# Four graph layers in one program: GpSimd masks the last layer's blocks, its seeds lie in PSUM halves, and the second layer has two accumulators and merged logits

**Profiler page.** The page is one execution under the profiler, slowest core; times in us unless marked ns, Lnnn a source line. Parts: engine busy times, 40 slices in busy tenths (PEclk is TensorE's granted clock), DMA queues, the critical chain, the costliest instruction groups (busy, mean ns, idle before and its releaser), DMA issues.

```text
span 1626.7 us, 24587 instructions
## 1 busy us (share of the span) xinstructions
PE 1521.0 (94%) x8502; PEld 580.1 (36%) x8502; DVE 1486.2 (91%) x2080; ACT 1011.7 (62%) x1224; POOL 868.3 (53%) x303
## 2 busy tenths in 40 slices
PE   8999999999999969999999999999999996888887
PEld 3444444444444422232323323232322322333333
DVE  5888888899999879899999999999999998999996
ACT  1000005999999855565565565555565559999995
POOL 0010011122111149999999999999999981111211
PEclk9999999999999979999999999999999997999999
DMA  9788788898888703222323222222232235676661
GB/s 391 261 278 283 276 285 292 309 344 331 325 322 334 293 30 105 79 105 78 105 79 104 81 102 84 99 79 104 79 104 79 104 110 221 265 270 264 264 264 45
DMA packets 43850, 310.09 MB, mean 191 GB/s; under 512 B 4993, under 2 KB 4994, under 8 KB 6658
## 3 DMA queue, kind: packets, MB, share of 16 engines
q1 hardware_dynamic: 39026, 273.91, 46.4%
q10 hardware_dynamic: 4752, 35.13, 5.3%
HBM read 273.37 MB, written 35.65 MB: 190 GB/s over the span
## 4 chain that ended last, share of the span: by engine, by line
PE 64%; DVE 17%; ACT 10%; issue 7%; DMA 1%; ACTq 1%; POOL 1%; DVEq 0%; SPq 0%
PE ps L410 15%; PE ps L624 12%; PE ps L581 12%; PE ps L594 11%; PE ps L675 5%; DVE ring L1371 3%; DVE work L1316 2%; ACT work L749 2%; DVE ring L1378 2%; PE ps L459 2%; DVE work L1187 2%; ACT work L743 2%; DVE work L1379 1%; DVE work L1192 1%; ACT work L753 1%
## 5 line engine op out<-in xcount | busy, mean ns | idle before, releaser
L361 POOL TENSOR_TENSOR work<-work,ring 128x1536 f32<-128x1536 f32 (+1 forms) x256 | 741.4, 2936 | 11.0 <-DVE work L1316 11.0
L1316 DVE SCALAR_TENSOR_TENSOR work<-ps,wn,ring 128x512 f32<-128x512 f32 x1024 | 678.4, 742 | 17.5 <-ACT ps L867 14.8
L581 PE MATMUL ps<-work,en 128*1 128x512 f32 x1024 | 265.8, 595 | 7.9 <-DVE work L1316 7.9
L624 PE MATMUL ps<-work,gat 128*32 128x512 f32 x1280 | 265.5, 593 | 4.7 <-POOL work L361 4.6
L594 PE MATMUL ps<-work,gat 128*32 128x512 f32 x512 | 262.5, 594 | 6.3 <-ACT work L914 6.3
L583 PE MATMUL ps<-work,wd_m 128*3 128x512 f32 x512 | 263.0, 595 | 0.0
L582 PE MATMUL ps<-work,wd_h 128*2 128x512 f32 x512 | 263.0, 595 | 0.0
L606 PE MATMUL ps<-ring,wd_a 128*3 128x512 f32 x512 | 262.3, 594 | 0.0
L624 PE MATMUL ps<-work,wp 128*32 128x512 f32 x512 | 261.7, 593 | 0.0
L675 PE MATMUL ps<-work,xt 128*128 128x512 f32 x512 | 228.5, 601 | 27.2 <-ACT work L966 25.4
L410 PE MATMUL ps<-ring,xb 128*128 128x512 f32 x512 | 228.9, 598 | 8.4 <-ACT agg L801 8.4
(11 more groups left out here) (207 smaller groups left out, 2895.9 us busy)
## 6 DMA issues: line engine op xcount, KB each, us to landing
ring<-in_adjT_dram SPq DMA_DIRECT2D x160, 1024.0 KB, 5.1
ring<-in_adj_dram SPq DMA_DIRECT2D x64, 1024.0 KB, 4.9
s_kept<-work ACTq DMA_DIRECT2D x32, 1024.0 KB, 5.7
work<-s_kept SPq DMA_DIRECT2D x32, 1024.0 KB, 4.8
out_dram<-stage SPq DMA_DIRECT2D x8, 256.0 KB, 5.3
xt<-in_x_T_dram ACTq DMA_DIRECT2D x1, 1536.0 KB, 8.0
xa<-in_x_nat_dram SPq DMA_DIRECT2D x1, 1024.0 KB, 12.7
wp<-in_wpack_dram SPq DMA_DIRECT2D x1, 704.0 KB, 15.2
```

The lines of the kernel that those rows point to most:

```text
L361: nc.gpsimd.tensor_tensor(tau2[:, nt % NTAU, 0:k, :], tau[:, nt % NTAU, 0:k, :], a.unsqueeze(1).broadcast_to([P, k, CH]), ALU.mult).then_i ...
L581: mm(bank[5][h * FO:h * FO + 1, :], en[:, nt, h:h + 1], tau[:, slot, h, :], **flags)
L624: last = mm(bank[4][h * FO:(h + 1) * FO, :], g, tau2[:, slot, h, :], **flags)
L1316: v.scalar_tensor_tensor(out=tau[:, nt % NTAU, h, :], in0=bank[h], scalar=wn[:, nt, h:h + 1], in1=a, op1=ALU.mult, op0=ALU.is_lt if h == M ...
```

**Starting point.**

| what | value |
|---|---|
| median of 3 runs | 1628.16 us (1627.64 to 1628.84) |
| profiled execution: its own time | 1628.5 us |
| profiled execution: span | 1626.7 us |
| granted TensorE clock, mean | 0.98 |
| busy, whole span | PE 1521.0, DVE 1486.2, ACT 1011.7, POOL 868.3 us |
| 325 to 570 us (layer 1 only) | of 245: PE 231.8, DVE 225.7, ACT 234.2, POOL 49.6 us |
| 1400 to 1626 us (layer 3 only) | of 226: PE 194.6, DVE 208.6, ACT 202.4, POOL 40.3 us |

**Reference program.**

```python
x = layernorm(x + relu((inv_deg * A_prime) @ x @ W.T + b))     # layer 0, A_prime = a*adj + (1-a) on the diagonal
msg = relu((adj @ x) @ W_msg.T + b_msg)                        # layer 1
x = layernorm(x + gru_cell(msg, x))
# layer 2: attention with 4 heads of 32
h = (x @ W2.T).reshape(n, 4, 32)
C = alpha_src[None] + alpha_dst[:, None]                       # the logits: sums of h * att
tau = adj.T * exp(max(0.2 * C, C))
x = layernorm(x + einsum(adj.T * tau / tau.sum(1), h) + bias)
# layer 3
h = x @ W3 + B
mask = (adj < 0.5) & ~eye
r = where(mask, adj, 1)
S = where(mask, exp(-(1/r - 1/mu)**2 / (2*sigma**2)), 0)
x = layernorm(x + S @ h)
```

**Patch.** In layer 3 the cut goes to GpSimd as two operations (compare into `gat`, multiply into the ring), from the end of layer 2 on. The seeds go into two PSUM halves of 1024 elements (banks 0 to 3) in place of the slots of `inv`; seed m waits, half by half, for refine m - 1. ScalarE's order has the seeds two blocks ahead in place of one. The diagonal part and the residual go from GpSimd to VectorE, in PSUM bank 7. The first chunk takes three stored blocks first. In layers 0 and 1 two copies by GpSimd are left out (the results are written in their place at once), layer 1 sums into bank 7 and bank 0 in turn, and its logits come from the same matmul as the head products. TensorE's loops over chunks are unrolled.

The core of the diff; `shift`, `acc`, `with_logits` are as named.

```diff
+def block_order(c):
+    return (1, 3, 5, 0, 2, 4, 6, 7) if isinstance(c, int) and c == 0 else tuple(range(NBLK))
+def multiplied(c, b):
+    return c * NBLK + block_order(c).index(b) + 1
...
+        def acc(c):
+            return bank[0] if c % 2 else bank[7]
+        def sum_bank(c):
+            return bank[4 + c % 2]
+        def seed_half(k):
+            return ps[:, 2 * k:2 * k + 2, :].rearrange("p a q -> p (a q)")
+        def fresh_half(m, k):
+            return ring[:, m % KEPT, 2 * k:2 * k + 2, :].rearrange("p t q -> p (t q)")
... GpSimd
-                nc.gpsimd.tensor_copy(xb[:, chunk(c)], stage[:, :]).then_inc(l0_x_kept, 1)
-                nc.gpsimd.tensor_copy(xt[:, chunk(c)], stageT[:, :]).then_inc(l1_xt_kept, 1)
-            def l3_rest(c, first=False):
...
+            def cut(m):
+                pool.wait_ge(blk_in[m % RING], 16 * (3 * NCH * NBLK // RING + m // RING + 1))
+                r = ring[:, m % RING, :, :].rearrange("p t q -> p (t q)")
+                kept = gat[:, m % 2 * BW:(m % 2 + 1) * BW]
+                nc.gpsimd.tensor_scalar(kept, r, CUTOFF, None, ALU.is_lt).then_inc(l3_mask, 1)
+                pool.wait_ge(l3_mask, m + 1)
+                nc.gpsimd.tensor_tensor(r, r, kept, ALU.mult).then_inc(l3_cut, 1)
+            pool.wait_ge(l2_mult, NCH * NT)
+            for m in range(FRESH):
+                cut(m)
... TensorE, layer 1
                 for t in range(TPC):
-                    last = mm(bank[2][:, t * 2 * HEADS:(t + 1) * 2 * HEADS], stageT[:, t * P:(t + 1) * P], ws[:, :], ...
-                for t in range(TPC):
-                    last = mm(bank[1][:, t * P:(t + 1) * P], stageT[:, t * P:(t + 1) * P], wp[:, W2T:W2T + F], ...
+                    last = mm(bank[1 + t // 2][:, t % 2 * wide:(t % 2 + 1) * wide],
+                              xt[:, c * CH + t * P:c * CH + (t + 1) * P], w2s, start=True, stop=True)
...
-                    if tail and b == 0:
-                        pe.wait_ge(l1_acc_taken, c)
-                    products(1, xb, c, b, l1_mult)
+                    products(acc(c), xb, b, l1_mult)
... TensorE, layer 3
+            def l3_chunk(c):
+                for b in block_order(c):
+                    l3_block(c, b)
+                    if b == 1:
+                        l3_transpose(c - 1)
... ScalarE, layer 1
                 kept_sense(c - 1, 2)
+                l1_relu(c - 1)
                 kept_seed(c, 0)
                 kept_store(c - 1, 2)
-                l1_relu(c - 1)
... ScalarE, layer 3
+            def seed(m):
+                act.wait_ge(l3_cut, m + 1)
+                for k in range(2):
+                    if m > 0:
+                        act.wait_ge(l3_inv, 2 * (m - 1) + k + 1)
+                    o.step(fn(seed_half(k), fresh_half(m, k), ACT.Ln, bias=tinyc))
+                    o.settle()
+                    fn(seed_half(k), seed_half(k), ACT.Exp, scale=-1.0).then_inc(l3_seed, 1)
...
+            def l3_chunk(c, begin=0):
+                for j in range(begin, KEPT):
+                    m = c * KEPT + j
+                    if m + 2 < FRESH:
+                        seed(m + 2)
+                    sense(m)
+                    if c > 0 and j == 0:
+                        l3_take(c - 1)
+                    if c > 0 and j == 2:
+                        l2_rstd_seed(c - 1, l3_var, l3_rseed)
... VectorE, layer 3
-            def cut(c, j):
...
+            def refine(m):
+                c, b = m // KEPT, 2 * (m % KEPT)
+                if c > 0:
+                    dve.wait_ge(l3_mult, multiplied(c - 1, b))
+                for k in range(2):
+                    r, y = fresh_half(m, k), seed_half(k)
+                    dve.wait_ge(l3_seed, 2 * m + k + 1)
+                    then(v.tensor_tensor(r, r, y, ALU.mult))
+                    v.scalar_tensor_tensor(out=inv[:, b, k * HALF_W:(k + 1) * HALF_W], in0=r, scalar=2.0, in1=y,
+                                           op0=ALU.subtract, op1=ALU.mult).then_inc(l3_inv, 1)
+            def l3_residual(c):
                 dve.wait_ge(l3_tr, c + 1)
+                for t in range(TPC):
+                    q = slice(t * P, (t + 1) * P)
+                    step(v.scalar_tensor_tensor(out=bank[7][:, q], in0=xt[:, c * CH + t * P:c * CH + (t + 1) * P],
+                                                scalar=sdg[:, c * TPC + t:c * TPC + t + 1], in1=bank[7][:, q],
+                                                op0=ALU.mult, op1=ALU.add))
+                o.settle()
+                dve.wait_ge(l2_x_kept, NCH)
+                then(v.tensor_tensor(bank[7], bank[7], xb[:, c * CH:(c + 1) * CH], ALU.add))
+                l2_variance(bank[7])
+                o.settle()
+                l2_aggregate(l3_var)
+            def l3_finish(c):
+                dve.wait_ge(l3_rseed, c + 1)
+                then(shift())
+                if c > 0:
                     dve.wait_ge(l3_stored, 16 * c)
+                normalise(bank[7], l3_norm)
...
+            for c in range(1, NCH):
+                for j in range(KEPT):
+                    refine(c * KEPT + j)
+                    if j == 2:
+                        l3_residual(c - 1)
+                    if j == 3:
+                        l3_finish(c - 1)
```

More of the change, by code:

```diff
@@ L41 @@
 ODD = NT // 2
+HALF_W = BW // 2
+FRESH = NCH * KEPT
 PER_L0, PER_L1, PER_L2, PER_L3 = 23, 21, 15, 18
@@ L118, in gnn_layers_kernel @@
         wd = sb("wd", [P, HEADS, P])
-        ws = sb("ws", [P, 2 * HEADS])
+        ws = wp[:, W2N:W2N + 2 * HEADS]
+        w2s = wp[:, W2T:W2T + F + 2 * HEADS]
         sc = sb("sc", [P, 8])
@@ L154, in gnn_layers_kernel @@
         neg_h = attd[:, :, :].rearrange("p h m -> p (h m)")
-        sel_n = wp[:, W2N:W2N + 2 * FO]
-        sel_d = wp[:, W2N + 2 * FO:W2N + 2 * FO + 2 * HEADS]
+        sel_n = wp[:, W2N + 2 * HEADS:W2N + 2 * HEADS + 2 * FO]
+        sel_d = wp[:, W2N + 2 * HEADS + 2 * FO:W2N + 4 * HEADS + 2 * FO]
         wd_h = sb("wd_h", [P, NT, 2])
@@ L299, in load_s @@
                     .then_inc(kp_in[b // 2], 16)
-            for j in range(RING):
+            for j in range(RING - 1):
                 sp.wait_ge(l2_mult, NCH * NT - (RING - 1 - j) * TPB)
@@ L305, in _ @@
                 sp.wait_ge(kp_out[j], 16 * NCH)
+            sp.wait_ge(l2_mult, NCH * NT - 2)
+            load_s(0, 1)
+            load_s(0, 5)
             sp.wait_ge(l2_mult, NCH * NT)
-            for b in range(1, NBLK, 2):
-                load_s(0, b)
+            load_s(0, 3)
+            load_r(0, RING - 1)
+            load_s(0, 7)
             def layer3(c):
@@ L404, in setup, with products @@
                 pe.wait_ge(s_ident, 2)
-            def products(layer, x, c, b, done):
+            def products(to, x, b, done):
                 for t in range(TPB):
                     jt = b * TPB + t
-                    last = mm(bank[0], x[:, jt * P:(jt + 1) * P], ring[:, b % RING, t, :],
+                    last = mm(to, x[:, jt * P:(jt + 1) * P], ring[:, b % RING, t, :],
                               start=(jt == 0), stop=(jt == NT - 1))
@@ L431, in l0_transpose @@
                 pe.wait_ge(l0_norm, c + 1)
-                transpose(bank[3], stage, l0_tr)
+                transpose(bank[3], xb[:, c * CH:(c + 1) * CH], l0_tr)
             def l0_chunk(c, tail, first_tail=False):
@@ L454, in _ @@
             l0_chunk(1, tail=True, first_tail=True)
-            with pe.Fori(2, NCH) as c:
+            for c in range(2, NCH):
                 l0_chunk(c, tail=True)
@@ L484, in l1_transpose @@
                 pe.wait_ge(l1_norm, c + 1)
-                transpose(bank[7], stage, l1_tr)
+                transpose(bank[6], stage, l1_tr)
             def l1_attend(c):
                 pe.wait_ge(l1_xt, c + 1)
+                wide = F + 2 * HEADS
                 for t in range(TPC):
-                    last = mm(bank[2][:, t * 2 * HEADS:(t + 1) * 2 * HEADS], stageT[:, t * P:(t + 1) * P], ws[:, :],
-                              start=True, stop=True)
-                for t in range(TPC):
-                    last = mm(bank[1][:, t * P:(t + 1) * P], stageT[:, t * P:(t + 1) * P], wp[:, W2T:W2T + F],
-                              start=True, stop=True)
+                    last = mm(bank[1 + t // 2][:, t % 2 * wide:(t % 2 + 1) * wide],
+                              xt[:, c * CH + t * P:c * CH + (t + 1) * P], w2s, start=True, stop=True)
                 last.then_inc(l1_g_ps, 1)
@@ L532, in _ @@
             pe.wait_ge(l1_npre, NCH)
-            pe.wait_ge(l1_xt_kept, 1)
+            pe.wait_ge(l1_xt, 1)
             for h in range(2):
@@ L656, in _ @@
             l2_num(NCH - 1, NT - 1, True)
[L657 to L660, removed]
             def l3_transpose(c):
                 pe.wait_ge(l3_acc_taken, c + 1)
[L665 to L678, removed]
-                        l3_transpose(c - 1)
+                if c > 0:
+                    pe.wait_ge(l3_norm, c)
@@ new lines, in l3_transpose, with l3_block @@
```

(186 more changed lines are left out.)

29 lines of the change are left out of this document (13 added, 16 removed).

**After the run.** Slower: a run takes 8.0% more time than it did.

| | before | after |
|---|---|---|
| median | 1627.9 us (1625.92 to 1628.84, 4 runs) | 1758.45 us (1757.44 to 1758.92, 4 runs) |
| ratio of after to before, 95% interval | | 1.0797 (1.0785 to 1.081) |
| span of the profiled execution | 1626.7 us | 1755.6 us |

A forecast was written before the change was run, and what follows sets the result against it. The prediction took the last layer to be bound by ScalarE at about 33 us a chunk plus 10 us of waits for VectorE's late refines: 1628 + 63 + 5 - 8, rounded down to 1684 us, range 1650 to 1702.

The forecast's parts named there:

- 63 us more for six chunks: Last layer, steady state: the period becomes 33 + 10 = 43 us a chunk, +63 us over six periods.
- 5 more at the layer's start: Start of the last layer: the first seed, at 1338.4 us before, starts about 5 us later.
- 8 less from the second layer: Second layer, held by ScalarE 234 of 245 us: fewer copies and waits there and at its ends save about 8 us.
- rounded to 56: Whole kernel: 1628 + 63 + 5 - 8, rounded down a little for stalls that overlap, to 1684 us.
- VectorE is relieved, ScalarE needs about 33 us a chunk: Last layer: the cuts leave VectorE; split seeds add about 0.3 us a block to ScalarE, making about 33 us a chunk.
- the 32.5 us from copy to copy: Last layer before the change: from one copy of the sum (1390.57) to the next (1423.02) is 32.5 us.
- the way to the faster side: Last layer: if refines are not late, ScalarE runs at 31.5 us a chunk, about 1618 us in all; faster 0.09.
- The residual and the norm of the chunk before each hold back one refine a chunk, for 5.5 and 4.7 us, and a chunk takes 43 us: Last layer: VectorE's residual and normalisation stand ahead of refines the single-buffered seeds need, losing 5.5 and 4.7 us; period 43 us.
- GpSimd, at most 9 and likelier 7 us a block, "is no limit": Last layer: GpSimd's two operations on 2048 elements take at most 9 us a block, likelier 7, and do not limit.
- The first seed starts about 5 us later: Start of the last layer: the first seed, at 1338.4 us before, starts about 5 us later because of GpSimd's cut.
- The second layer (layer 1) and its ends give back 8 us: Second layer, held by ScalarE 234 of 245 us: fewer copies and waits there and at its ends give back about 8 us.
- The transpose comes after two blocks of TensorE, 6.6 us behind the copy: Last layer: the residual waits for the transpose, which follows two blocks of TensorE, 1397.14 against the copy's 1390.57 us.

**Why the prediction missed its size.**

The main cause of the slowdown is in the last layer: each chunk takes 49.5 us in place of 32.9, 99.7 of the 128.9 us between the profiled spans, because two chains of waits, each long enough to hold a chunk at 44 to 47 us alone, meet at ScalarE's seeds. The first is a block's way to the seed: the ring's refill stands in SyncE's order behind a load that waits for TensorE, lands 6.7 us later, and then needs 9.9 us of GpSimd. The second is VectorE's order: the residual and the norm of the chunk before stand ahead of a refine for which the next seed waits.

Three edits of the changed kernel show it: the residual and the norm put behind those refines, GpSimd's compare left out (the block is multiplied by itself), and the refills issued two blocks earlier. With the order alone changed a chunk took 46.9 us; with the compare alone left out 44.4; with the refills alone issued earlier 44.2; with order and compare 38.8; with order and refills 39.8; with all three 33.2 us, and the kernel was 1.14% slower than before (0.97 to 1.31%) in place of 8.0%.

The forecast had 63 us more for six chunks, 5 more at the layer's start, 8 less from the second layer and nothing at the end, rounded to 56. Measured were 99.7 for six chunks, 23.7 up to the first copy of layer 3's sum, and 5.5 behind the seventh. Point by point:

- *VectorE is relieved, ScalarE needs about 33 us a chunk.* Right: with all three waits lifted a chunk took 33.2 us with ScalarE busy 196 of 200 us. Relieving VectorE of the cuts could therefore gain nothing beside a ScalarE that was busy 193 of 200 us already, and the halved seeds cost it time. Two figures beside it were off: the 32.5 us from copy to copy are the first and shortest of six (mean 32.9), and the way to the faster side was reckoned with 31.5 us a chunk, against the forecast's own 33.
- *The residual and the norm of the chunk before each hold back one refine a chunk, for 5.5 and 4.7 us, and a chunk takes 43 us.* The mechanism was right and is shown. With only the refills issued earlier, the seeds' first operation (L997 there) waited for the refine (L1420) at these two places, behind the residual and behind the norm, and a chunk took 44.2 us:

```profile
1474.02 1.12 ACT L997 ACTIVATE ps<-ring,sc 128x1024 f32<-128x1024 f32 x1 [4.55 <-DVE work L1420]
...
1487.44 1.12 ACT L997 ACTIVATE ps<-ring,sc 128x1024 f32<-128x1024 f32 x1 [4.47 <-DVE work L1420]
```

The forecast 63 us for six chunks fit this kernel and the one without the compare (6 x 11.4 = 68 above the kernel before).
- *GpSimd, at most 9 and likelier 7 us a block, "is no limit".* This is the step that failed. GpSimd took 9.9 us a block: 5.36 for the compare and 4.52 for the multiply. The two durations that the estimate started from, carried on in a line to 2048 elements, give 4.6 us an operation and 9.2 for two, and the compare was taken to be cheaper. But the pace was not the fault by itself: with the refills issued earlier GpSimd still took 9.9 us a block, 39.6 a chunk, and a chunk took 44.2 us, as without the compare; only with VectorE's order changed as well did it set the chunk, at 39.8 us. What failed is the overlap: GpSimd was taken to work beside the others, and SyncE's order, which the change left as it was, had no term in the sum. From 1400 to 1755 us SyncE stood 292.2 us at the loads of stored blocks, waiting for TensorE, with the refills behind them. So GpSimd waited for its block 15 times in 26, and a seed for GpSimd 14 times: there the load's 6.7 us and GpSimd's 9.9 us lie in the chain. That is the step from about 44.3 to 49.5 us a chunk, 31 us over six chunks.
- *The first seed starts about 5 us later.* It started 8.2 us later (1346.57 against 1338.38), but the first copy of the sum came 23.7 us later. GpSimd cut the first eight blocks without a gap, 9.9 us each; the second seed waited 5.15 us for it. Behind that seed, in ScalarE's order, stands the end of the layer before (layer 2), for which TensorE waits: its transposes began at 1366.25 us in place of 1355.52. The fourth seed then waited 5.45 us for VectorE, in whose order the last step of that layer stands ahead of a refine. Leaving the compare out gave 7.9 us of it back.
- *The second layer (layer 1) and its ends give back 8 us.* They gave 1.3 us. There ScalarE's copies of the sum came every 38.6 us before (441.62 to 480.24) and every 38.8 after (441.46 to 480.24): TensorE lost 7.5 us of busy time in the 245 us from 325 to 570, while ScalarE, which holds this layer, was busy 234.5 us as against 234.2. ScalarE's five waits of 0.7 to 0.8 us for VectorE, 3.6 us in all, stand in both traces; GpSimd's copies, which are gone, were not their cause. The two rows below are from the waits from 325 to 570 us, first of the kernel before, then of the one after, and show where TensorE's gain went: into a wait for VectorE.

```profile
PE ps L466 <- DVE gat L1178: 3.8, 6, 2.1
```

```profile
PE ps L492 <- DVE gat L1208: 12.2, 6, 3.0
```

- *The transpose comes after two blocks of TensorE, 6.6 us behind the copy.* It did (6.66 us, 1461.57 to 1468.23). But two blocks, sixteen matmuls, took 7.13 us before without a gap, and 8.6 to 10.2 after, where TensorE had waited 4.5 to 7.8 us ahead of them. Behind a gap of 5.01 us the granted clock was 0.50, that is 1.2 GHz, from 1473.80 to 1477.00 us, and 0.99, close to 2.4 GHz, from 1477.00 to 1482.50 (mean from 1400 to 1600 us 0.85, before 1.00). The Trainium skill, "TensorE: Matmul & The Clock Gate", Part 1, has it that the throttled state is the default and activity releases it; the trace agrees, with a mean of 1.00 again once the waits were lifted. The slower blocks delay the sum, and with it the stored blocks' loads and the refills behind them, and so add to both chains. How much of the 16.6 us a chunk they are was not tried apart.

What stays open: two buffers of seeds, and the cuts back on VectorE beside the rest of the change, were not tried. The loop on SyncE was written out in the same edit as the earlier refills; by itself it was not tried, but the kernel without the compare, with the loop as it was, came to the same 44.4 us a chunk.

**What to carry to other kernels.**

Before work moves to an engine with idle time, follow one piece of data around the whole loop, with the transfer that brings it and the queue in whose order that transfer is issued. Beside VectorE's order the same 9.9 us of GpSimd a block cost nothing while its blocks came early (44.2 us a chunk, as without the compare), and 5 us a chunk when they came late; with VectorE's order changed too, they set the chunk (39.8 us). When a buffer goes from several slots to one, list what stands ahead of its consumer in program order, and move it behind. And look first at whether a second engine is as full as the one that is relieved; then there is little to win.

**What the runs showed of the hardware.**

- GpSimd's compare of 128 x 2048 fp32 against a constant took 5.36 us, its multiply of two tiles 4.52 us, and a multiply of a tile by itself 3.60 us.
- These durations were steady (5359 to 5364 ns for the compare in four kernels) beside a VectorE that read one operand from PSUM; in layer 3 of the kernel before, GpSimd's operations on a quarter of the elements took 2.6 and 3.1 us in the mean beside a VectorE with both inputs in SBUF. The one that began while VectorE stood idle (1599.93 us) took 1.04 us, and the VectorE operation that met it 3.00 in place of 2.29. The Trainium skill, "SBUF — State Buffer", section "SBUF: two separate sides", tells of a port pair that the two engines share and that a VectorE operation with two SBUF inputs locks; these rows agree with it.
- ScalarE's halves of 1024 elements, in PSUM, took 1.11 and 1.01 us where the whole of 2048, in SBUF, took 1.99 and 1.91: splitting a seed costs 0.3 us a block.
